# Self attention on one core: the next head's query and key projections stand between the long score tiles, and the long value products behind all score tiles

**Profile.** How to read it: one execution, slowest core, us unless ns; L and a number is a source line. 1 busy time by engine, 2 the same in 40 slices (tenths; PEclk the granted TensorE clock), 3 DMA queues, 4 the chain that set the end, 5 groups by cost and what they waited for, 6 DMA issues and landing times.

```text
span 2726.1 us, 42082 instructions
## 1 busy us (share of the span) xinstructions
PE 2379.9 (87%) x15332; PEld 1573.8 (58%) x15333; DVE 1538.5 (56%) x4508; ACT 920.1 (34%) x1960; POOL 309.3 (11%) x418
## 2 busy tenths in 40 slices
PE   7777899998787899998777989998777989969998
PEld 4444566665444665665444665664443765649997
DVE  4445477854554468855445567845445567743443
ACT  3233133653332134553222134643222234622221
POOL 2000011110000010210000010200000010122111
PEclk9888999998898999998888999998888999989999
DMA  4444400002544300003454200003544100042111
GB/s 127 94 101 94 82 16 1 2 14 66 112 106 87 82 1 1 2 14 75 110 109 97 62 1 1 2 14 84 113 104 98 39 1 1 2 165 71 58 52 37
DMA packets 245150, 156.78 MB, mean 58 GB/s; under 512 B 23995, under 2 KB 236168, under 8 KB 244584
## 3 DMA queue, kind: packets, MB, share of 16 engines
q1 hardware_dynamic: 240216, 141.35, 22.9%
q0 software_dynamic: 4752, 13.02, 1.4%
HBM read 39.29 MB, written 14.32 MB: 20 GB/s over the span
## 4 chain that ended last, share of the span: by engine, by line
PE 57%; SPq 20%; DVE 10%; DMA 6%; issue 3%; ACT 2%; POOL 2%; DVEq 0%; POOLq 0%; ACTq 0%
SPq L516 20%; PE ps L1319 11%; PE ps L1349 6%; PE ps L1036 5%; DMA arena<-arena 5%; PE ps L1415 5%; PE ps L1429 4%; PE ps L1095 4%; PE ps L1284 4%; PE ps L1017 3%; DVE arena L1598 3%; PE ps L972 2%; PE ps L907 1%; PE ps L923 1%; PE ps L1150 1%
## 5 line engine op out<-in xcount | busy, mean ns | idle before, releaser
L1036 PE MATMUL ps<-arena 128*128 128x512 f32 (+3 forms) x768 | 341.4, 564 | 231.1 <-DMA arena<-arena 215.1
L858 ACT ACTIVATE arena<-ps 128x512 f32<-128x512 f32 (+1 forms) x640 | 320.1, 552 | 272.5 <-PE ps L1319 269.7
L786 ACT ACTIVATE arena<-ps,neg_max 128x128 f32<-128x128 f32 (+7 forms) x256 | 189.8, 741 | 641.0 <-DVE neg_max L1583 640.7
L1319 PE MATMUL ps<-arena 32*128 32x256 f32 (+1 forms) x2560 | 386.7, 379 | 0.0
L1036 PEld LDWEIGHTS ps<-arena 128*128 128x128 f32 x768 | 157.7, 214 | 353.8 <-DMA arena<-arena 221.3
L1598 DVE STREAM_TRANSPOSE arena<-arena 128x512 f32<-128x512 f32 (+3 forms) x384 | 195.0, 552 | 265.0 <-DMA arena<-arena 263.9
L1319 PEld LDWEIGHTS ps<-arena 32*128 32x128 f32 x2560 | 272.7, 184 | 111.8 <-issue 72.9
L1284 PE MATMUL ps<-arena 32*128 32x512 f32 (+3 forms) x1536 | 332.5, 523 | 3.9 <-ACT arena L848 3.9
L1017 PE MATMUL ps<-arena 128*128 128x512 f32 (+3 forms) x768 | 321.9, 532 | 4.1 <-ACT arena L764 3.0
L1017 PEld LDWEIGHTS ps<-arena 128*128 128x128 f32 x768 | 157.1, 211 | 176.7 <-issue 153.4
L990 PE MATMUL ps<-turned_t,arena 128*128 128x512 f32 x512 | 230.1, 599 | 1.1 <-ACT turned_t L751 1.1
(11 more groups left out here) (218 smaller groups left out, 3213.2 us busy)
## 6 DMA issues: line engine op xcount, KB each, us to landing
arena<-arena SPq DMA_DIRECT2D x512, 128.0 KB
arena<-arena SPq DMA_DIRECT2D x512, 64.0 KB
arena<-in_w_qkv SPq DMA_DIRECT2D x32, 384.0 KB, 3.9
arena<-in_w SPq DMA_DIRECT2D x2, 4096.0 KB, 16.7
xres_ids<-sorted_res SPq DMA_DIRECT2D x35, 129.0 KB, 2.2
xin<-sorted_rows SPq DMA_DIRECT2D x35, 128.0 KB, 2.0
xin<-in_x SPq DMA_DIRECT2D x4, 1024.0 KB, 5.3
w_out<-in_w_out SPq DMA_DIRECT2D x1, 1024.0 KB
```

The source lines that it names most:

```text
L786: nc.scalar.activation(probs[:, TRI[t]:TRI[t] + n], ps[:, buf:buf + 2, :].rearrange("p a n -> p (a n)")[:, 0:n], ACT.Exp, bias=neg_max[:, ...
L858: nc.scalar.activation(mprobs_t[n % BUFS][:, j, 0:QUARTER + more], ps[:, item_bank(n, j), 0:QUARTER + more], ACT.Exp).then_inc(mexp_done, 1)
L1036: nc.tensor.matmul(ps[:, 6 + g, t0 * P:BANK].rearrange("p (t a j) -> p t a j", a=4, j=BLK), v_rows[h % 2][:, kb, :], probs_t[:, u, :, t0:H ...
L1319: return nc.tensor.matmul(ps[:, item_bank(n, j), kb * QUARTER:kb * QUARTER + n_q], k_heads_t[rows_j, g, keys_at:keys_at + P], q_heads_t[ro ...
```

**Old kernel.**

- median of 3 runs: 2726.37 us (2725.19 to 2728.48)
- the profiled execution: 2728.24 us, its span 2726.1 us
- mean granted TensorE clock: 0.935 of full speed
- busy share of the span: TensorE 87%, VectorE 56%, ScalarE 34%, GpSimd 11%
- self attention, heads 1 to 7: some 36 to 37 us per head, four batches

**Task.**

```python
qkv = jnp.einsum('bnc,fc->bnf', xn, w_qkv)          # xn: 4 x 1024 x 256
q, k, v = ...                                       # 8 heads of 128
q = q * scale_attn
sim = jnp.einsum('bihd,bjhd->bhij', q, k)
sim = jnp.where(causal_mask, neg, sim)
attn = jax.nn.softmax(sim, axis=-1)
out = jnp.einsum('bhij,bjhd->bihd', attn, v)        # 1024 x 1024 per head and batch
```

**Modification.** Three things, in the programs of three engines:

- TensorE: the projection of queries and keys of head h+1 (it was done for head h+2, whole, after the last score tile of head h) is cut into its four pieces, and one stands ahead of each of `scores(h, 4)` to `scores(h, 7)`. Units 4 to 11 of head h-1 stand together behind `scores(h, 7)`. Head 0, the last head's units and the work behind self attention are as before.
- ScalarE: `take_qk` follows the same order, one piece ahead of each of `self_exp(h, 4)` to `self_exp(h, 7)`.
- VectorE: `turn_low` of tiles 0 and 1 moves from step 4 to step 5 of the head, so all four stand together behind `tile_max(h, 5)` and `tile_norm(h, 4)`.

```diff
-UNITS_AT = ([0], [1], [2], [3], [4, 5], [6, 7], [8, 9], [10, 11])
...
 # ScalarE
                 take_v(1)
-                take_qk(2)
                 for h in range(1, HEADS):
                     for t in range(NT):
+                        if h + 1 < HEADS and t >= 4:
+                            take_qk(h + 1, [t - 4])
                         self_exp(h, t)
                         if t == 4:
                             take_out(h - 1, 0)
                     take_out(h - 1, 1)
                     if h + 1 < HEADS:
                         take_v(h + 1)
-                    if h + 2 < HEADS:
-                        take_qk(h + 2)
...
 # TensorE
                 project_v(1)
-                project_qk(2)
                 if b > 0:
                     pe.wait_ge(route_ready, b)
                 for h in range(1, HEADS):
                     for t in range(NT):
+                        if h + 1 < HEADS and t >= 4:
+                            project_qk(h + 1, [t - 4])
                         scores(h, t)
-                        use_probs(h - 1, UNITS_AT[t] if h < HEADS - 1 else LAST_UNITS_AT[t])
+                        if h == HEADS - 1:
+                            use_probs(h - 1, LAST_UNITS_AT[t])
+                        elif t < 4:
+                            use_probs(h - 1, [t])
                     if h + 1 < HEADS:
+                        use_probs(h - 1, range(4, 12))
                         project_v(h + 1)
-                    if h + 2 < HEADS:
-                        project_qk(h + 2)
...
 # VectorE
-                        if t == 4:
-                            turn_low(h, 0)
-                            turn_low(h, 1)
                         if t == 5:
-                            turn_low(h, 2)
-                            turn_low(h, 3)
+                            for n in range(HALF):
+                                turn_low(h, n)
```

**Effect.** New time over old: 0.9396, so faster.

| | before | after |
|---|---|---|
| median of 4 runs | 2725.78 us | 2561.16 us (2557.16 to 2565.67) |
| ratio | | 0.9396, 95% interval 0.9377 to 0.9415 |
| profiled execution, its span | 2728.24, 2726.1 us | 2562.67, 2560.5 us |
| mean granted TensorE clock | 0.935 | 0.967 |
| predicted | | 2554 us, range 2540 to 2602 |

The changed kernel is 165 us faster, 6.0%. The page of the changed kernel, busy time and the granted clock in 40 slices; it answers to the earlier trace rows.

The account below looks back on a forecast made before the run. A DMA loop of 36.5 us per head bounds the kernel; 24 turns falling from 876.9 to 702.3 us gain 174.6, less 2.6 in head 0, so 172.0 us. Forecast 2554 us, range 2540 to 2602.

Parts of the forecast that it names:

- The bound: Self attention: a loop through DMA issue, landings and transposes limits at 36.5 us per head; TensorE's work is 26.5 us.
- What the change takes out of it: From high landing to low moves, only four low transposes remain: 1.8 us instead of 8.1.
- Slack of tile 5: Score tile 5 and its extreme need 12.4 of the 15.3 us between low and high landing: slack 2.9 us.
- VectorE's room behind the landing: VectorE has 9.6 us of work after the high landing, against 13.5 before high transposes could start: slack 3.9 us.
- The size: 24 turns between high landings fall from 876.9 to 702.3 us; gain 172.0 us after head 0's loss.
- Head 0: Each batch's first head, where nothing waits: low moves come 0.64 us later, four times, 2.6 us lost.
- TensorE's gap: Ahead of unit 0, waiting for the low landing: TensorE idles some 2.4 us in a turn of 28.85.
- VectorE's wait: VectorE stops at the first low transpose until the high landing and waits longer there, at no cost.
- TensorE's work per head: TensorE needs 26.5 us per head, with units 4 and 5 taking 1.88 us as a pair.
- Rival B: TensorE becomes the limit at 29.8 us per head by half speed behind each gap: 2567 us, chance 0.17.
- Rival C: Low and high DMA stages each stretch by 1 us when packed closer: 48 us, 2602 us, chance 0.17.
- D and E: TensorE stays at half speed, 3120 us, chance 0.02; no effect because tile 5 is late, 2726 us, chance 0.02.

Follow-up runs that it names:

- run 1: The changed kernel with VectorE's edit undone, the first two low transposes again ahead of the row extreme of score tile 5: 2602.0 us, ratio 0.9552.
- run 4: The changed kernel with the old table of units (4 and 5 ahead of score tile 5), projection's new place and VectorE's edit kept: 2775.39 us, ratio 1.0186.
- run 7: The changed kernel with an area of its own for the low transposes of heads 0 to 6: 2471.2 us, ratio 0.9078.
- run 3: The changed kernel with the projections back in their old place on TensorE and ScalarE, units 4 to 11 still behind all scores: 2565.64 us, ratio 0.9416.
- run 6: The changed kernel with two unread filler products in TensorE's gap ahead of unit 0, heads 2 to 7: 2558.85 us, ratio 0.9397.
- run 2: The kernel before with VectorE's edit alone, all four low transposes behind the row extreme of score tile 5: 2737.96 us, ratio 1.0051.

**Why the prediction held, point by point.**

- *The bound*, a loop through the DMAs and not TensorE: held. Runs 1 and 4 lengthened it without adding any work to TensorE, and the time followed; run 7 opened it.
- *What the change takes out of it*: held, 1.72 us against 1.8 forecast. Runs 3 and 4 show that the units' new place is the part that gains; run 1 shows that VectorE's edit belongs to it.
- *Slack of tile 5*: forecast 2.9 us, and VectorE stood idle 1.4 to 3.5 us before most landings. In the first turn of batch 0 only 0.5 us was left (its low transposes at 76.27).
- *VectorE's room behind the landing*: forecast 3.9 us before the high transposes, and VectorE stood idle 4.1 to 5.4 us there (4.19 in the row at 178.75). Held.
- *The size*: the gain was 165.6 us by the profiled executions, and 172.0 was forecast. The term that was mis-sized is the length of a turn: 29.61 in place of 28.85 (its four terms add up to 28.8) and 29.4, or 710.7 us in place of 702.3. I had read the high moves' 13.6 us in one undisturbed head. The mean was 13.92 before and 14.12 after. Before, that is mainly because a single DMA is at times issued in 0.9 to 1.4 us and not 0.66 (24 of the 384). The mean of all turns of before would have given 0.3 of the 0.5 us.
- *Head 0*: forecast 0.64 us lost, measured 1.03 in batch 0 (75.24 to 76.27). What lies between the last landing of a batch and the first of the next changed by -1.3 to +0.2 us, and the end of the kernel by +1.7; with the 1.03 that sums to +0.7, against 2.6 forecast.
- *TensorE's gap*: forecast 2.4 us, measured 2.3, and that is partly luck. The turn is longer than forecast and the work shorter, so that 3.7 us are left over (29.61 - 25.94); the other 1.4 us, in which the products at half speed must have a share, are not broken down here.
- *VectorE's wait*: wrong. I wrote that it would wait longer at the low transposes. Of its wait for the DMAs, 263.9 us in total before and 195.6 after, the part ahead of the low transposes fell from 173 to 73 us, since the turn is shorter while its work is the same. The part ahead of the high transposes grew, from 91 to 123 us.
- *TensorE's work per head*: 26.5 us forecast, 25.94 by run 7. The forecast took the pair's whole duration, 1.88 us, and its stretch up to the end of the last row, but neighbouring rows overlap: 163.69 to 165.41 above is 1.72 us from start to start for a row of 1.88. Twice 0.16 us is some 0.3 of the 0.6; the rest is not broken down.
- *Rival B*, half speed behind the new gap: it happens in 14 of the 20 middle heads and costs no time, by run 6. The Trainium skill ("TensorE: Matmul & The Clock Gate", "HAM oscillation — how this bites in real kernels") says that matmul groups parted by DMA waits, in its example of some 3 to 5 us, start throttled each time. The waits of before, 5 to 10 us, agree with it: the value products behind each of the 28 ran at half speed, 3.78 us for a pair. Behind the shorter gaps of now, 1.4 to 3.8 us, it is so only in part: in 14 of 20 the clock fell, and in six, of 1.4 to 2.0 us, it did not.
- *Rival C*, transfers stretched by closeness: 0.2 us a turn on the high moves and none on the low ones, not the 2 us priced. By the sign that the prediction had set for it, a high stage over 14 us, it came true with 14.12; but that sign was drawn from the 13.6 us, and the stage already took 13.92 before. Of the 0.2 us, 0.07 lies in the issue (10.71 and 10.78 us from the first to the last of the 16) and 0.12 behind the last issue (3.22 and 3.34 us to the landing, the longest 3.5 and 4.4). So a small stretch of the transfers is seen; what causes it stays open. Two turns of the 24 (14.86 and 15.80 us) carry about half of the 0.2.
- *D and E*: nothing of them was seen.

**What to carry to other kernels.**

When an engine waits for a transfer, look for the work that stands between one landing and the issue of the next on every engine of the loop. Giving the waiting engine other work gains nothing if that work stands in the loop, and makes the loop longer (run 4, 51 us slower); taking out what need not wait is what gains (run 3, 159 us). When a buffer is split to open such a loop, list each wait on the old buffer, as the second may be worth more than the one in mind.

Read the length of a stage as a mean over all its occurrences, and an engine's work as the distance between starts in an unbroken stretch.

**What the runs showed that I had not expected.**

- The same two transposes moved by one step cost 13 us with one order of TensorE (run 2) and gain 41 to 46 us with the other (run 1 against the changed kernel).
- SyncE's issue, 0.65 us for each of 32 moves or 21.8 us back to back, is shorter than TensorE's 25.94 us a head. It was the landings and transposes between the issues, not the issue itself, that made the DMA path the limit.
